# Turned contexts kept in DRAM for the head attention, key parts in (d, h) order, constants by VectorE

### Which function is being tuned?

```python
# x (32, 100, 256), ctx (32, 1444, 256), mask (32, 100, 1444), all zeros here; fp32
x = x + xattn0(layernorm(x), K=ctx, V=ctx)     # one head, keeps the 54 largest scores of each row
x = x + ffn0(layernorm(x))                     # 2 experts of 8, chosen over all tokens
# the attention with 16 heads of 16 columns:
q = w8a8_linear(layernorm(x), wq, bq)          # (32, 100, 16, 16)
k = ctx @ wk.T + bk                            # (32, 1444, 16, 16)
v = ctx @ wv.T + bv
attn = softmax(q @ k.T / 4 + mask)
x = x + w8a8_linear(attn @ v, wo, bo)
x = x + gated_ffn_fp8(x)
```

### What was edited?

The memory attention stores each turned context (`ctxT`, 128 partitions x 2 x 1444) to a DRAM tensor, 1.48 MB a batch; its ScalarE waits, before it overwrites the tile, for the store of the batch before. The loads of masks move one batch later in the DMA queue. The head attention loads the turned context from that tensor into one of two tiles, and its turn slots are gone; the keys move to units 1, 3, ... 11 and the values to units 15, 17, ... 24. The weights of the keys are put in (d, h) order, so that the 16 rows of a term lie in partition order d*8+h, and each of the six terms of a half is one transfer of 128 x 1444 bf16; the copies inside the stack are gone. The constants are written by VectorE, and ScalarE no longer waits for them; TensorE waits for the first two, the pads of the turned tiles.

```diff
@@ -53,7 +53,10 @@
 PARTS = 3
 TERMS = 6
 STACK = TERMS * DH
+KEY_TERMS = (0, 1, 2, 0, 1, 0)
 MAXROWS = PARTS
+
+TWO_ONES = 1.0 + 16256.0 / 2.0 ** 23
 SUMCOL = DH
 VW = DH + 1
@@ -144,13 +147,14 @@
                 sp.dma_start(sc[:, i:i + 1], w[f"L0_xattn_{n}"].partition_broadcast(P)).then_inc(s_in, 16)
             for n in ("bq", "bv", "bo"):
                 sp.dma_start(t[f"{n}_row"][:], w[f"L1_xattn_{n}"].partition_broadcast(S)).then_inc(rows_in, 16)
-            sp.dma_start(t["bk"][:], w["L1_xattn_bk"].rearrange("(c p) -> p c", p=P),
-                         allow_slow_non_contiguous=True).then_inc(rows_in, 16)
+            for k in range(KC):
+                sp.dma_start(t["bk"][:, k:k + 1], w["L1_xattn_bk"][k * P:(k + 1) * P].rearrange("(h d) -> d h", d=DH),
+                             allow_slow_non_contiguous=True).then_inc(rows_in, 16)
             for q in range(4):
                 n = B // 4
                 sp.dma_start(t["X"][:, q * n:(q + 1) * n, :],
                              w["x"][q * n:(q + 1) * n].rearrange("b s d -> s b d")).then_inc(rows_in, 16)
-            sp.wait_ge(rows_in, 16 * 8)
+            sp.wait_ge(rows_in, 16 * 9)
         @block.gpsimd
         def _(pool):
@@ -191,7 +195,7 @@
             ch.link(dve.scalar_tensor_tensor(out=t["coef"][:], in0=sc[:, 10:11], scalar=float(D) ** -0.5, in1=sc[:, 5:6],
                                              op0=ALU.mult, op1=ALU.mult))
-            dve.wait_ge(rows_in, 16 * 8)
+            dve.wait_ge(rows_in, 16 * 9)
             ch.link(dve.tensor_scalar(t["bq_row"][:], t["bq_row"][:], float(DH) ** -0.5, None, ALU.mult))
         @block.scalar
@@ -201,6 +205,10 @@
             act.activation(sc[:, 5:6], sc[:, 3:4], ACT.Exp).then_inc(act_done, 1)
             for i, n in enumerate(names):
                 act.wait_ge(turned_done, i + 1)
+                if n == "wk":
+                    act.activation(t["wkT"][:].rearrange("p c (k d h) -> p (c k) h d", k=KC, d=DH),
+                                   turned[n][:].rearrange("p c (k h d) -> p (c k) h d", k=KC, d=DH), ACT.Copy).then_inc(copied, 1)
+                    continue
                 act.activation(t[f"{n}T"][:], turned[n][:], ACT.Copy).then_inc(copied, 1)
             for i, n in enumerate(quant):
                 act.wait_ge(turnedq_done, i + 1)
@@ -356,7 +364,7 @@
     eng.dma_start(tile[0:REST, RUN, :], ctx[b, RUN * P:L, :]).then_inc(sem, 16)
-def memory_attention(g, t, w):
+def memory_attention(g, t, w, ct_dram):
     nc = g.nc
@@ -397,6 +405,7 @@
     chain, nmax_ready, exp_done, att_ready = g.sem("topk_chain"), g.sem("nmax_ready"), g.sem("exp_done"), g.sem("att_ready")
     at_full, at_free, pv_full, oT_ready = g.sem("at_full"), g.sem("at_free"), g.sem("pv_full"), g.sem("oT_ready")
     y_full, y_done = g.sem("y_full"), g.sem("y_done")
+    ct_out = g.sem("ct_out")
     cand_done, short_ready, short_full = g.sem("cand_done"), g.sem("short_ready"), g.sem("short_full")
     TT = CHUNKS // 2
     AT = CHUNKS // 4
@@ -410,19 +419,33 @@
             def load_mask(b, u):
                 sp.dma_start(mt[u % 2][:], mask[b]).then_inc(m_in[u % 2], 16)
+            def store_turned(b):
+                for r in range(2):
+                    sp.wait_ge(tr_free[r], (b + 1) * (TT // 2) + 1)
+                sp.dma_start(ct_dram[b], CT[:]).then_inc(ct_out, 16)
+
             for u in range(CS):
                 load(u, u)
-                if u >= 2:
-                    sp.wait_ge(m_seen, u - 1)
-                load_mask(u, u)
+                if u < 2:
+                    load_mask(u, u)
+            store_turned(0)
+            store_turned(1)
+            sp.wait_ge(m_seen, 1)
+            load_mask(2, 0)
             with sp.Fori(1, B // CS) as i:
                 for u in range(CS):
                     b = i * CS + u
+                    store_turned(b - 2)
                     sp.wait_ge(pv_full, b - (CS - 1))
                     load(b, u)
-                    sp.wait_ge(m_seen, b - 1)
-                    load_mask(b, u)
+                    sp.wait_ge(m_seen, b - 2)
+                    load_mask(b - 1, u + 1)
+            store_turned(B - 2)
+            sp.wait_ge(m_seen, B - 2)
+            load_mask(B - 1, 1)
+            store_turned(B - 1)
+            sp.wait_ge(ct_out, 16 * B)
         @block.gpsimd
         def _(pool):
@@ -522,7 +545,9 @@
         @block.scalar
         def _(act):
-            def copy_context(b):
+            def copy_context(b, first=False):
+                if not first:
+                    act.wait_ge(ct_out, 16 * b)
                 for n in range(TT):
                     r = n % 2
                     act.wait_ge(tr_full[r], b * (TT // 2) + n // 2 + 1)
@@ -571,7 +596,7 @@
                 copy_mix(b - 1)
                 look(b, i, u)
-            copy_context(0)
+            copy_context(0, True)
             copy_scores(0, 0)
             copy_context(1)
             exps(0, 0)
@@ -1080,7 +1105,7 @@
                 split(B - 1, 1, step)
-def head_attention(g, t, w, q_dram, x_dram, y_dram):
+def head_attention(g, t, w, ct_dram, q_dram, x_dram, y_dram):
@@ -1092,13 +1117,12 @@
     nc = g.nc
     PAIRS = B // 2
-    ctx, mask = w["ctx_2048"], w["mask_BxSxS2_ff0"]
+    mask = w["mask_BxSxS2_ff0"]
     HH = H // 2
     HQ = H // 4
     UNITS = 2 * CHUNKS
     LP = CHUNKS * P
-    C = g.sb("hctx", [P, CHUNKS, D])
-    CT = g.sb("hctxT", [P, KC, LP])
+    CT = [g.sb(f"hctxT{u}", [P, KC, LP]) for u in range(2)]
     kparts = g.sb("k_parts", [P, PARTS, KC, L], BF16)
     krest = [g.sb(f"k_rest{r}", [P, BANK]) for r in range(2)]
     KSF = [g.sb(f"k_stack{u}", [STACK + MAXROWS, H * L + LP - L], BF16) for u in range(2)]
@@ -1128,19 +1152,16 @@
-    CONSTS = 11
+    CONSTS = 12
     TS = CHUNKS // 2
...
     MAX_UNIT = CHUNKS
-    TURN = [("turn", s, 1) for s in range(TS)]
     KEYS = [("keys", s, 1) for s in range(len(KB))]
     VALS = [("values", s, 1) for s in range(TS)]
     maxes = [("max", s, 0) for s in range(len(MS))]
     SIDES = [[] for v in range(UNITS + 1)]
-    for n, x in enumerate(TURN):
-        SIDES[n // 2].append(x)
     ROWS = [(0, HH), (HH, HH + HQ), (HH + HQ, H)]
     SIDES[2] += [("rows", 1, -1), ("rows", 2, -1)]
@@ -1148,13 +1169,13 @@
         end = CHUNKS if v < CHUNKS else UNITS
         left = len(maxes) - (len(MS) // 2 if v < CHUNKS else 0)
         SIDES[v] = [maxes.pop(0) for _ in range(left // (end - v))] + SIDES[v]
-    for x, v in zip(KEYS, (4, 6, 8, 10, 12, 13)):
+    for x, v in zip(KEYS, (1, 3, 5, 7, 9, 11)):
         SIDES[v].insert(0, x)
     SIDES[MAX_UNIT + 2].append(("rows", 0, 0))
     for s, x in enumerate(VALS):
-        SIDES[CHUNKS + 2 * s + 2].append(x)
-    START = TURN + KEYS + VALS
+        SIDES[min(CHUNKS + 2 * s + 3, UNITS)].append(x)
+    START = KEYS + VALS
     for step, v in enumerate(OUT_UNITS):
         SIDES[v].append(("out", step, -2))
     FRONT = [x for side in SIDES for x in side]
@@ -1170,7 +1191,7 @@
     c_in, q_in, x_in, x_stored = g.sem("hc_in"), [g.sem(f"hq_in{f}") for f in range(2)], g.sem("hx_in"), [g.sem(f"hx_stored{u}") for u in range(2)]
     m_in = g.sem("hm_in")
-    k_in, kk_in = [g.sem(f"k_stack_in{q}") for q in range(2)], [g.sem(f"k_copies_in{q}") for q in range(2)]
+    k_in = [g.sem(f"k_stack_in{q}") for q in range(2)]
     full, free = [g.sem(f"front_full{r}") for r in range(RING)], [g.sem(f"front_free{r}") for r in range(RING)]
     hi_done, split_done, mid_done = g.sem("k_hi_done"), g.sem("k_split_done"), g.sem("k_mid_done")
     consts, acc_set, mx_chain, mx_ready = g.sem("h_consts"), g.sem("acc_set"), g.sem("mx_chain"), [g.sem(f"mx_ready{f}") for f in range(2)]
@@ -1201,8 +1222,10 @@
     with nc.Block() as block:
         @block.sync
         def _(sp):
-            def load_ctx(b):
-                load_context(sp, C, ctx, b, c_in)
+            def load_turned(b, u, first=False):
+                if not first:
+                    sp.wait_ge(c_in, 16 * b)
+                sp.dma_start(CT[u][:, :, 0:L], ct_dram[b]).then_inc(c_in, 16)
             def load_rows(b, u, f):
                 sp.dma_start(QS[u][0:STACK, f * HH:(f + 1) * HH, :], q_dram[b, :, f * HH:(f + 1) * HH, :]).then_inc(q_in[f], 16)
@@ -1219,20 +1242,14 @@
                 sp.wait_ge(split_done, b * len(KB) + (k + 1) * len(BLOCKS) + 2)
-                for h in range(HP):
-                    for p in range(PARTS):
-                        sp.dma_start(KS[u][p * DH:(p + 1) * DH, k * HP + h, :],
-                                     kparts[h * DH:(h + 1) * DH, p, k, :]).then_inc(k_in[k], 16)
-                sp.wait_ge(k_in[k], (b + 1) * 16 * PARTS * HP)
                 heads = slice(k * HP, (k + 1) * HP)
-                sp.dma_start(KS[u][3 * DH:5 * DH, heads, :], KS[u][0:2 * DH, heads, :]).then_inc(kk_in[k], 16)
-                sp.dma_start(KS[u][5 * DH:6 * DH, heads, :], KS[u][0:DH, heads, :]).then_inc(kk_in[k], 16)
-
-            def turned(order, base):
-
```

(74 more changed lines are left out.)

### What did one profiled run look like?

The page is one execution under the profiler, slowest core; times in us unless marked ns, Lnnn a source line. Parts: engine busy times, 40 slices in busy tenths (PEclk is TensorE's granted clock), DMA queues, the critical chain, the costliest instruction groups (busy, mean ns, idle before and its releaser), DMA issues. The chain is left out here.

```text
span 3521.0 us, 83809 instructions
## 1 busy us (share of the span) xinstructions
PE 3051.8 (87%) x30125; PEld 2078.9 (59%) x30125; DVE 2005.4 (57%) x5791; ACT 1753.2 (50%) x2779; POOL 615.7 (17%) x661
## 2 busy tenths in 40 slices
PE   4789788967999964999999999999999999999527
PEld 3566566654666642566666666666666666666314
DVE  3577877761434340656565655565555556556366
ACT  2444344422334332465555656565656565555438
POOL 0000000000000015323231313232222323231000
PEclk6999899967999986999999999999999999999769
DMA  2423223301001112655455545554555555454211
GB/s 59 135 96 114 93 93 99 111 7 51 24 29 30 30 53 57 128 106 121 94 116 102 119 99 118 102 120 100 114 106 102 120 102 118 94 119 85 58 38 38
DMA packets 108429, 307.97 MB, mean 87 GB/s; under 512 B 32252, under 2 KB 65032, under 8 KB 96904
## 3 DMA queue, kind: packets, MB, share of 16 engines
q1 hardware_dynamic: 108168, 303.96, 37.0%
HBM read 142.22 MB, written 19.66 MB: 46 GB/s over the span
## 5 line engine op out<-in xcount | busy, mean ns | idle before, releaser
L1581 DVE TENSOR_REDUCE block_max<-front 100x1 f32<-100x512 f32 (+1 forms) x1536 | 940.2, 653 | 806.7 <-PE front L1343 806.3
L1499 ACT ACTIVATE probs<-hs 128x800 f32<-128x800 f32 (+1 forms) x768 | 618.9, 835 | 116.1 <-PE hs L1379 114.2
L1343 PE MATMUL front<-k_stack,hq_stack 96*100 96x512 bf16 (+1 forms) x1536 | 520.3, 382 | 40.2 <-DMA k_stack<-k_stack 23.9
L1379 PEld LDWEIGHTS hs<-hq_stack,k_stack 99*128 99x128 bf16 x6144 | 361.5, 99 | 128.4 <-issue 39.2
L1558 POOL TENSOR_TENSOR k_rest<-k_rest,k_parts 128x512 f32<-128x512 f32 (+1 forms) x192 | 211.3, 1101 | 1287.0 <-ACT k_parts L1480 1280.2
L1379 PE MATMUL hs<-hq_stack,k_stack 99*128 99x100 bf16 x6144 | 406.7, 208 | 31.6 <-issue 30.0
L1331 PE MATMUL front<-wvT,hctxT 128*128 128x256 f32 x1536 | 382.1, 392 | 4.3 <-ACT k_rest L1478 3.3
L1326 PE MATMUL front<-hctxT,wkT 128*128 128x512 f32 (+1 forms) x768 | 353.9, 584 | 2.0 <-ACT hctxT L1467 0.8
L1395 PE MATMUL hacc<-probs,values 128*17 128x100 f32 x12288 | 348.3, 251 | 6.8 <-ACT probs L1499 6.1
L1395 PEld LDWEIGHTS hacc<-probs,values 128*17 128x17 f32 x12288 | 247.8, 97 | 156.0 <-issue 131.3
L1484 ACT ACTIVATE values<-front 128x512 f32<-128x512 f32 x192 | 114.6, 597 | 420.0 <-PE front L1331 420.0
(11 more groups left out here) (269 smaller groups left out, 3558.7 us busy)
## 6 DMA issues: line engine op xcount, KB each, us to landing
k_stack<-k_parts SPq DMA_DIRECT2D x1536, 45.1 KB, 2.1
k_stack<-k_stack SPq DMA_DIRECT2D x64, 722.0 KB, 5.5
ctx<-in_ctx_dram SPq DMA_DIRECT2D x32, 1408.0 KB
hctx<-in_ctx_dram SPq DMA_DIRECT2D x32, 1408.0 KB
k_stack<-k_stack SPq DMA_DIRECT2D x64, 361.0 KB, 8.5
mask<-in_mask_BxSxS_ff_dram SPq DMA_DIRECT2D x32, 564.1 KB
q_stacks<-q_stackT SPq DMA_DIRECT2D x32, 300.0 KB, 2.6
hq_stack<-q_stacks SPq DMA_DIRECT2D x64, 150.0 KB, 2.6
```

The source lines that it names most:

```text
L1343: last = pe.matmul(r[0:S, 0:m], QS[u][0:STACK, h, :], KS[u][0:STACK, h, c:c + m], start=True, stop=not masked)
L1379: last = pe.matmul(dst, KSF[u][:, c:c + P], QS[u][:, f * HH + h, :], start=True, stop=not masked)
L1499: act.activation(pr[v % PRS][0:WIDTH[j], :, :], sc[v % 2][0:WIDTH[j], :, 0:HQ * S], ACT.Exp).then_inc(e_done, 1)
L1581: dve.tensor_reduce(bmax[:, h, n:n + 1], r[0:S, 0:BLOCKS[n][1]], AX.X, ALU.max).then_inc(free[i % RING], 1)
```

### How long did it take before?

| | |
|---|---|
| median of 3 runs | 3515.42 us (3513.57 to 3520.74) |
| profiled execution | 3522.79 us, span 3521.0 us |
| mean granted TensorE clock | 0.934 |
| PE busy | 3051.8 us (87%) |
| DVE busy | 2005.4 us (57%) |
| ACT busy | 1753.2 us (50%) |
| POOL busy | 615.7 us (17%) |
| DMA | 307.97 MB, mean 87 GB/s |
| k_stack<-k_parts | 1536 transfers, 45.1 KB each |
| hctx<-in_ctx_dram | 32 transfers, 1408.0 KB each |

### What did the forecast say?

TensorE was taken to set the pace in the head attention. From 3515 us, 105 us for the turns and 50 us for the start came off, giving 3360 us, with a range of 3300 to 3440 us.

### Did it help?

Change in run time: +6.6%.

The changed kernel takes 3749.57 us (median of 4 runs, 3740.67 to 3757.24) against 3518.08 us before in the same runs: a ratio of 1.0656, 95% interval 1.0622 to 1.069. It is slower by 231 us, where 3360 us was forecast. The profiled execution has a span of 3738.9 us and a mean granted clock of 0.907 (0.934 before).

The account below looks back on a forecast made before the run.

Parts of the forecast that it names:

- The step that failed: Start of the head attention: six transfers of a term, 2.2 MB, take 12 us at the stack copies' 185 GB/s.
- the strongest way to a slower kernel: Head attention: 16-partition transfers well under 185 GB/s make ScalarE wait some 10 us a batch: 3680 us; chance of slower 0.06.
- The turns: Head attention: removing the turns of the context from TensorE saves 3.3 us for each of 32 batches.
- TensorE sets the pace, so what is taken from it comes off the time: Head attention: VectorE waits 697 us of 1820 us for TensorE's score blocks, so work taken from TensorE shortens the time.
- the 105 us: Head attention: the whole gain forecast from removing TensorE's context turns, 3.3 us for each of 32 batches.
- The start: Start of the head attention: VectorE's constants, loading the turned context and six transfers of a term together save 50 us.
- faster stacking: Start of the head attention: six transfers, 12 us, replace 24 issues, a wait and two copies; part of the 50 us.
- The memory attention: Memory attention: storing 1.48 MB more a batch costs 0 us, at most 1 us a batch, as the queue stands empty.

### Why was the prediction wrong?

**The main cause.** The six transfers of a term that replace 24 small ones, a wait and two copies make the kernel slower, because, as far as the traces tell, they hold up the supply of TensorE's instructions. With this part alone undone the changed kernel took 3457.8 us instead of 3749.6 us; with this part alone the kernel before took 3709.4 us instead of 3509.7 us. Each of these transfers writes only 16 partitions. A half batch of keys, 768 packets of 2888 B, kept the DMA engines taken for 18.3 to 19.6 us, in which everything that they moved came to 116 to 129 GB/s, at a share of 0.97 to 1.06. In that time TensorE stopped for 6.4 to 8.9 us at the turn of its loop, and for 1.5 to 5.9 us in the middle of runs of identical products. A batch took 69.1 us instead of the 59.1 us with the old transfers (means between turns of the loop). Of these 10.0 us, 6.6 us are idle time (10.3 against 3.7 us, from the busy 1361.8 and 1499.3 us of 1600), and 3.4 us are the same work at the lower clock that is granted after each stop. Thirty batches of that make 300 us, and 292 us were measured. In the old slot order the same part costs less, 200 us: there a batch grew from 60.1 to 67.0 us, by 5.3 us of idle time and 1.6 us of slower work, and the stops at the loop's turn were shorter, 2.5 to 6.0 us. Why the slot order makes that difference is not shown.

**What points to the fetch.** If the next block of instructions comes late, TensorE stands without any semaphore to wait for. That is what the trace has: 32 products cut into 19 and 13 by 5.59 us. The DMA rows list a queue of kind "instruction" with blocks of 16,384 B. Between 2082 us and 2092 us a single such block is moved. The DMA rows from 2087 to 2088 us show it (packets, MB, share):

```profile
q1 hardware_dynamic: 45, 0.11, 108.4%
q8 instruction: 1, 0.02, 11.7%
```

It runs from 2087.9 to 2089.8 us, while TensorE, standing since about 2085.6 us, goes on at 2091.97 us. The same pairing stands at every stop of over 1 us that ends with "issue" between 1500 and 3100 us, in the traces of the kernel before, the changed kernel and the five variants of the experiments: 140 stops, and behind each TensorE goes on 1.2 to 2.6 us after the end of such a block. By chance that would be so for about one stop in seven, for a block comes only every 10 us or so. What moves is the block's start. At the turn of the loop it begins 1.1 to 0.2 us ahead of the stop in the kernel before, but 2.3 to 5.1 us into the stop in the changed kernel; its own transfer takes 1.0 to 2.1 us before and 1.6 to 1.9 us after. The Trainium skill ("Runtime: NRT & Kernel Launch", section "Instruction fetch mechanics") says that the sequencer fetches blocks of 256 instructions (16 KiB) through its own DMA queue while the block before executes, and that a taken branch whose target lies outside the two blocks at hand forces a fetch before execution goes on. The trace agrees: the blocks are 16,384 B, and stops at the loop's turn are there before the change too, at 1.5 to 3.7 us. Which engine a block belongs to is not in the trace; that these are TensorE's is inferred from the stops, and no run moved the fetches by themselves.

**What about the transfers does it.** With the same bytes in the same packets, but written to 96 partitions at a time (so that the stack held other values), the kernel took 3455.0 us in one run, and a stop at the loop's turn lasted 2.80 us at 278 to 280 GB/s, against 6.67 us at 112 to 121 GB/s with narrow transfers, both with the DMA share at about 1 and with the stop some 4.3 us behind the first transfer. At the turns of that kernel the instruction block began at most 0.6 us into the stop. With half of the narrow transfers left out the kernel took 3570.6 us in one run; the stops inside the values products went, those at the turn stayed. The Trainium skill ("SBUF — State Buffer", section "Door 1: The DMA port swizzle") states that a transfer's bandwidth goes by how many of 16 ports its partitions reach, with 4 ports and about 109 GB/s for partitions 0 to 15. The trace agrees: a half batch, 2.22 MB in a median of 19.0 us, is 117 GB/s, and rows of 2 us inside such a stretch, with other traffic in them, have 112 to 121 GB/s. The old small transfers also write 16 partitions each, but SyncE issues them 0.68 us apart (16.39 us for 24), and while they run the DMA engines move 71 GB/s at a share of 0.35 (2016.0 to 2019.9 us of the trace before). They do not fill the engines there, and the instruction blocks come in time for all but 1.5 to 3.7 us at the loop's turn. The old copies inside the stack do fill them (share 0.88 to 1.61 at 185 GB/s from 2028 to 2034 us of the trace before), but for some 6 us only, and TensorE is busy all through. How a fetch is held up ahead of its own transfer, in line behind packets or by writes that a port doesn't take, stays open.

**The step that failed.** The prediction took 185 GB/s for the six transfers, from copies inside the stack that write 32 and 16 partitions in packets of 23,104 B. The six transfers of a half, which write 16 partitions each, got 117 GB/s together and took 19.0 us instead of the 12 us counted. The prediction did name slow narrow transfers as the strongest way to a slower kernel, but had them delay ScalarE, which waits for the old parts to be read. That wait hardly occurs: in the changed kernel ScalarE waited for key transfers once, for 5.4 us. The delay showed in TensorE itself, in stops with no semaphore behind them, 170 us of them from 1500 to 3100 us. The transfers were judged by whether they end in time for those who read the keys; what else uses the DMA engines was not asked. The profile before had a hint: TensorE's stops of up to 3.7 us at the loop's turn, ended by "issue", each followed by a stretch at the lower clock, were passed over: the effect of the transfers on TensorE's instructions was put at nothing, without a reason.

**The turns: right in size, but largely given back.** 3.3 us a batch were forecast for the turns taken from TensorE. With the key part undone, TensorE's busy time per batch fell from 58.4 to 55.3 us, by 3.1 us. The batch fell only from 60.1 to 59.1 us, for 2.0 us came back as idle time. The new order leaves three of a batch's 24 units, 12 to 14, without keys or values; in unit 13 VectorE has five small instructions to do between maxima, TensorE waits 1.57 us for it, and then runs 3.4 us at a granted clock of 0.62. With the last key block put back into unit 13 (all keys two units later) the wait went, and the kernel took 3418.5 us instead of 3457.8 us. The step "TensorE sets the pace, so what is taken from it comes off the time" holds only where VectorE's maxima still hide behind other products. So the 105 us were mis-sized: in that kernel the stretch of the head attention's scores shortened by 35 us (1867.5 to 1832.5 us), and by 69 us (to 1798.6 us) once the keys were moved.

**The start: right in kind, too large.** 50 us were forecast for the start of the head attention, from constants by VectorE, loading instead of turning, and faster stacking. The first product of the first pass came 36.2 us sooner (1360.2 instead of 1396.5 us), the first of the scores 32.2 us sooner. Nearly all of it is the part from constants and loading: the keys products began at 1323.0 instead of 1357.5 us, 34.4 us sooner, where 37 us were forecast. Faster stacking gave only 1.8 us: from there to the first product of the first pass it was 37.2 instead of 39.0 us, the last 10.65 us of it a wait for the keys' transfers.

**The memory attention: right.** No cost was forecast for storing 1.48 MB a batch. Its scores products end at 719.8 us after the change and at 719.7 us before, and the store lands in 5.8 us. They begin 7 us sooner after the change, so it is at most 0.2 us a batch; ScalarE waited for a store once, for 10.6 us.

### What carries over to other kernels?

Before many paced transfers are joined into few large ones, look at how many partitions each writes and at what else needs the DMA engines; a kernel with long unrolled code and a loop has its own instructions among their load. Stops of the busiest engine that end with "issue", at the turn of a loop or inside a run of like instructions, are the sign, and the DMA share and the GB/s of that stretch, taken together, tell whether the engines are held up rather than used. When work is taken from the engine that sets the pace, its slots must be spread again, or the units left thin are paced by the next engine, and here the clock was lower behind each such wait (0.62 for 3.4 us after one of 1.57 us).

### What did the runs show of the hardware?

- Transfers from 128 partitions to 16, in packets of 2888 B, drained at 112 to 121 GB/s with all 16 DMA engines taken; from 96 partitions to 96, with the same packets, at 278 to 293 GB/s.
- A stop of TensorE at the loop's turn lasts 1.3 to 3.7 us with paced transfers under way, 2.6 us on average and 3.8 us at most with wide unpaced ones, and with narrow unpaced ones 6.4 to 8.9 us in the new slot order and 2.5 to 6.0 us in the old one. Behind every stop of this kind TensorE went on 1.2 to 2.6 us after an instruction block had landed.
- A stop costs clock as well: 6.6 us of more idle time a batch brought 3.4 us of slower work in the new slot order, 5.3 us brought 1.6 us in the old one, and the granted clock was 0.50 in the six us after a stop of 6.39 us.
